# One reduction over two PSUM banks for the row maxima of a softmax, in a cross-attention and mixture-of-experts layer

## The chip, the cores and the metric

The program runs on one core of a Trainium2 chip. The metric is the device time of one execution in microseconds (us), median of three runs. The core's engines run their own instruction streams and meet at semaphores: TensorE (PE, with its weight loads shown as PEld), VectorE (DVE), ScalarE (ACT), GpSimd (POOL) and SyncE (SP), which issues DMA transfers.

## What is computed

One layer on `x` of 4 x 512 x 512 and a context of 4 x 1601 x 128, all float32: a latent cross-attention with 16 heads, then a mixture of 8 experts. Around the change only the attention matters:

```
scores = jnp.einsum('bhsr,bhlr->bhsl', q_r, k_r)      # 512 queries x 1601 keys, per batch and head
attn = jax.nn.softmax(scores, axis=-1)
ctx_c = jnp.einsum('bhsl,bld->bhsd', attn, kv_r)
```

The softmax subtracts the maximum of each row of scores. A row has 1601 scores, so it is worked on in four chunks of 402, 402, 402 and 395 columns.

## The kernel before

The attention goes through 4 batches, each a prologue (layer norm, rotary tables, the first keys) and then 16 heads; the expert part follows. The order on every engine is written out by hand: the function `head` stands once for each engine, and lists its steps for one head in a fixed order. In the same `head`, TensorE also works on the head before (its last context sums and its output projection) and on the head after (its query and keys).

A head has four row tiles of 128 queries, `t` = 0 to 3, and each row tile has four score chunks, `c` = 0 to 3. The path of one row tile:

- TensorE, `score(t, c)` (L467 and L468): two matmuls give a chunk of scores in PSUM. `score_bank` has four banks, chunk `c` is in bank `c`, and a bank is written again for the next row tile once ScalarE has taken its chunk (`exp_done`).
- VectorE, `maximum(t, c)` (L983): waits for `scores_ready` and reduces one chunk of 402 (or 395) columns to column `c` of `mx`.
- VectorE, `shift(t)` (L988): reduces the four columns of `mx` to the negated row maximum `nmax`.
- ScalarE, `exps(t)` (L745): four exponentials, one a chunk, into `e32`.
- TensorE, `turned(t, g)` (L483): transposes of `e32` into `turn_bank`, in four groups `g` of four, four, four and one. There are two turn banks, group `g` uses bank `g % 2`. So a group waits until VectorE is done with the group two before it (`e_lo`, waited for in `turn`).
- ScalarE, `turn_hi` (L673): copies the turned group into `eT_hi`; VectorE, `turn_lo` (L864, the helper `low`): subtracts that from the turned group into `eT_lo` and signals `e_lo`.
- TensorE, `context` (L504): products of `eT_hi` and `eT_lo` with the values.

The helper `low` at L864 serves many tiles, so the rows are told apart by tile. VectorE executes its list strictly in order: when it waits for a chunk of scores, all that stands behind has to wait too. For the third row tile (`t` = 2) TensorE's list reads: `score(2, 0)`, `turned(1, 0)`, `score(2, 1)`, `chain_b`, `score(2, 2)`, `turned(1, 1)`, `turned(1, 2)`, `score(2, 3)`. VectorE's list for it is quoted under the change.

Of the kernel before, what the change touches and what calls it, by code (L numbers as in the profile page):

```python
# [17 lines left out]
ALU = mybir.AluOpType  # L18
AX = mybir.AxisListType
# [12 lines left out]
CHUNKS = [(c * CH, min(CH, L + 1 - c * CH), min(CH, L - c * CH)) for c in range(4)]  # L32
# [76 lines left out]
def attention(nc, mem, sem, x, kv, w_first, w_keys, w_fold, fold_o, rope_q, rope_k, x1_dram, x1_stored,  # L109
# [61 lines left out]
    mx = sb("mx", [P, 4])  # L171
# [9 lines left out]
    score_bank = psum("score_bank", [P, 4, 512])  # L181
# [20 lines left out]
    scores_ready, max_part, nmax_ready = sem("scores_ready"), sem("max_part"), sem("nmax_ready")  # L202
# [10 lines left out]
    with nc.Block() as block:  # L213
# [648 lines left out]
        def _(dve):  # L862
            def low(out, full, high):
                return nc.vector.tensor_tensor(out, full, f32(high), ALU.subtract)  # L864
# [15 lines left out]
            def turn_lo(n, t, g):  # L880
                dve.wait_ge(e_hi, n * 16 + (4 * t + g + 1))
                half, k = t // 2, len(GROUPS[g])
                rows = P if g < 3 else LR
                cols = slice((t % 2) * P, (t % 2 + 1) * P)
                low(eT[half][1][0:rows, 4 * g:4 * g + k, cols], turn_bank[g % 2][0:rows, 0:k, :],
                    eT[half][0][0:rows, 4 * g:4 * g + k, cols]).then_inc(e_lo, 1)
# [19 lines left out]
            def keys_lo(at, i):  # L906
                dve.wait_ge(kr_hi, at.n * 2 + (i + 5))
                width = CHUNKS[2 * at.p + i][1]
                low(new_keys[1][:, 0:width], item_bank[:, 0:width], new_keys[0][:, 0:width]).then_inc(kr_lo, 1)

            def copy_o(n):
                dve.wait_ge(made_o, n + 1)
                if not (isinstance(n, int) and n == 0):
                    dve.wait_ge(wo_lo, n)
                    dve.wait_ge(o_stored, n * 16)
                nc.vector.tensor_copy(wo_in[:], turn_bank[1][:].rearrange("p k c -> p (k c)")).then_inc(copied_o, 1)

            def context_lo(n, half):
                dve.wait_ge(ctx_hi, n * 2 + (half + 1))
                cols = slice(half * HW, (half + 1) * HW)  # L920
                low(ctxT[1][:, cols], ctx_bank[:, cols], ctxT[0][:, cols]).then_inc(ctx_lo, 1)
# [23 lines left out]
            def norm(b, t):  # L945
                if t == 0:
                    dve.wait_ge(std_ready, b + 1)
                    nc.vector.reciprocal(rstd[:], std[:]).then_inc(rstd_ready, 1)
                    dve.wait_ge(rstd_ready, b + 1)
                if t >= 2:  # L950
                    dve.wait_ge(pro_turned, b * 8 + (t - 1))
                nc.vector.tensor_scalar(xn[t % 2][:], x_next[:, t, :], mv[:, t, 0:1], rstd[:, t:t + 1],
                                        ALU.subtract, ALU.mult).then_inc(xn_ready, 1)
# [7 lines left out]
            def rope_keys_products(b, first):  # L961

                dve.wait_ge(kv_loaded, b * 32 + 32)
                dve.wait_ge(rotary_in, b * 16 + 16)
                if not first:
                    dve.wait_ge(pv_done, b * 2 * H - 1)
                nc.vector.tensor_tensor(two(kv_t[:, :, 0:hc]), two(kv_in[:, :, hc:C]), trig(1, 0, fc), ALU.mult).then_inc(kv_mult, 1)
                nc.vector.tensor_tensor(two(kv_t[:, :, hc:C]), two(kv_in[:, :, 0:hc]), trig(1, fc, hc), ALU.mult).then_inc(kv_mult, 1)
                nc.vector.tensor_tensor(two(kv_r[:]), two(kv_in[:]), trig(0, 0, hc), ALU.mult).then_inc(kv_mult, 1)
# [6 lines left out]
            def head(at):  # L976
                n = at.n
                here, before, after, later = at.has(0), at.has(-1), at.has(1), at.has(2)

                def maximum(t, c):  # L980
                    if here:
                        dve.wait_ge(scores_ready, n * 16 + (4 * t + c + 1))
                        nc.vector.tensor_reduce(mx[:, c:c + 1], score_bank[:, c, 0:CHUNKS[c][2]], AX.X, ALU.max).then_inc(max_part, 1)  # L983

                def shift(t):
                    if here:
                        dve.wait_ge(max_part, n * 16 + (4 * t + 4))
                        nc.vector.tensor_reduce(nmax[:, at.p, t:t + 1], mx[:], AX.X, ALU.max, negate=True).then_inc(nmax_ready, 1)  # L988

                def turned(t, g):  # L990
                    if here:
                        turn_lo(n, t, g)

                def turned_before(g):
                    if before:
                        turn_lo(n - 1, ST - 1, g)

                maximum(0, 0)
                if later:
                    keys_lo(at, 0)  # L1000
                turned_before(0)
                turned_before(1)
                maximum(0, 1)
                maximum(0, 2)
                maximum(0, 3)
                shift(0)
                turned_before(2)
                if before:
                    context_lo(n - 1, 0)
                turned_before(3)  # L1010
                if at.h == H - 1 and at.next_batch is not None:
                    dve.wait_ge(qa_ready, n + 1)
                    pad_keys()
                if at.h == H and at.next_batch is not None:
                    norm(at.next_batch, 0)
                    norm(at.next_batch, 1)
                    rope_keys_products(at.next_batch, False)

                if before and at.fold:
                    copy_o(n - 1)  # L1020
                maximum(1, 0)
                maximum(1, 1)
                if after:
                    dve.wait_ge(qa_hi, n + 2)
                    low(qk[1][:], item_bank[:], qk[0][:]).then_inc(qa_lo, 1)
                maximum(1, 2)
                turned(0, 0)
                turned(0, 1)
                maximum(1, 3)
                if before:  # L1030
                    reciprocal(n - 1, 1 - at.p)
                shift(1)
                turned(0, 2)
                turned(0, 3)
                if after:
                    chain_rope(n + 1, 0)

                maximum(2, 0)
                maximum(2, 1)
                turned(1, 0)  # L1040
                if after:
                    chain_rope(n + 1, 1)
                turned(1, 1)
                maximum(2, 2)
                turned(1, 2)
                maximum(2, 3)
                turned(1, 3)
                if before:
                    context_lo(n - 1, 1)
                shift(2)  # L1050
                if after:
                    chain_rope(n + 1, 2)
                if before:
                    if at.h == 1:
                        dve.wait_ge(x1_loaded, at.b * 16 + 16)
                    add_output(n - 1, 1 - at.p, 0, at.h == 1)
                    add_output(n - 1, 1 - at.p, 1, at.h == 1)

                maximum(3, 0)
                turned(2, 0)  # L1060
                turned(2, 1)
                if later:
                    keys_lo(at, 1)
                maximum(3, 1)
                maximum(3, 2)
                maximum(3, 3)
                turned(2, 2)
                turned(2, 3)
                shift(3)
                if after:  # L1070
                    dve.wait_ge(qc_hi, n + 2)
                    low(qc[1 - at.p][1][:], item_bank[:], qc[1 - at.p][0][:]).then_inc(qc_lo, 1)
                if before:
                    add_output(n - 1, 1 - at.p, 2, at.h == 1)
                    add_output(n - 1, 1 - at.p, 3, at.h == 1)
                if at.h == H - 1 and at.next_batch is not None:
                    norm_stats(at.next_batch)

            def pad_keys():

                nc.vector.tensor_tensor(kv_in[:, LT - 1, :], ident[:], ident[:], ALU.subtract).then_inc(pad_ready, 1)
# [450 lines left out]
```

## Time and profile before

| | |
|---|---|
| median of 3 runs | 2733.22 us (2731.34 to 2739.01) |
| the profiled execution, its own time | 2734.92 us |
| its span in the trace | 2733.4 us |
| mean granted TensorE clock | 0.974 of full speed |
| busy share of the span: PE, PEld, DVE, ACT, POOL | 94%, 84%, 79%, 62%, 31% |
| `maximum` (L983) | 1024 instructions, 554.1 us busy |
| `shift` (L988) | 256 instructions, 36.5 us busy |

The profiled execution is one of its own, 1.70 us above the median. Its time lies 1.52 us above the span, which starts with the first instruction of the program. All stretches below are in us from the start of the span. The busy shares are means over prologues, heads and the expert part, which have different limits. An instruction's duration in the timeline overlaps the next one on its engine; the spacing of two starts is what an instruction occupies.

### The profile page before, as it was taken

How to read it: one execution, taken by the hardware profiler on the slowest of the kernel's cores; microseconds unless marked ns; L12 is line 12 of the kernel's file. 1: busy time of each engine (PE TensorE's matmuls, PEld its weight loads, DVE VectorE, ACT ScalarE, POOL GpSimd, SP SyncE). 2: the span in 40 equal slices, each digit the busy share in tenths (PEclk: the TensorE clock that was granted, in tenths of full speed). 3: DMA queues.
4: the chain of work that ended last, by engine and by line, in shares of the span. 5: the costliest groups of instructions: out<-in, count | busy, mean ns of one | idle time of the engine just before them, and what ended most of it. 6: DMA issues, size and time to landing. Idle time of an engine off the chain costs nothing. (4 is left out here: it accounts for less than half of the span.)

```text
span 2733.4 us, 47281 instructions
## 1 busy us (share of the span) xinstructions
PE 2574.9 (94%) x15572; PEld 2287.4 (84%) x15572; DVE 2158.1 (79%) x4386; ACT 1703.8 (62%) x4271; POOL 838.8 (31%) x696
## 2 busy tenths in 40 slices
PE   5999999978999999879999998799999997999997
PEld 4889899867989999769999998599999986888886
DVE  5888888867888888778888888688888877677775
ACT  3667666646676777557677666577677765344343
POOL 1334343313333333223344331233334420111111
PEclk8999999988999999989999999899999998999998
DMA  3222222121222221222221211222222223010100
GB/s 122 63 64 63 64 63 68 54 93 48 57 57 58 57 57 47 72 63 55 64 54 54 60 53 59 69 56 58 58 56 63 53 101 123 26 35 24 35 24 28
DMA packets 95464, 162.70 MB, mean 60 GB/s; under 512 B 13428, under 2 KB 56696, under 8 KB 93560
## 3 DMA queue, kind: packets, MB, share of 16 engines
q1 hardware_dynamic: 92088, 147.07, 18.9%
q0 software_dynamic: 2560, 8.39, 0.9%
q10 hardware_dynamic: 576, 4.19, 0.4%
q8 instruction: 132, 2.16, 0.3%
q14 instruction: 108, 0.88, 0.1%
HBM read 101.08 MB, written 12.58 MB: 42 GB/s over the span
## 5 line engine op out<-in xcount | busy, mean ns | idle before, releaser
L673 ACT ACTIVATE eT_hi<-turn_bank 128x512 fp32r<-128x512 f32 (+1 forms) x1024 | 485.6, 514 | 305.9 <-PE turn_bank L483 302.4
L864 DVE TENSOR_TENSOR eT_lo<-turn_bank,eT_hi 128x512 fp32r<-128x512 f32 (+1 forms) x1024 | 570.3, 583 | 121.5 <-ACT eT_hi L673 118.5
L983 DVE TENSOR_REDUCE mx<-score_bank 128x1 f32<-128x402 f32 (+1 forms) x1024 | 554.1, 566 | 101.1 <-PE score_bank L468 100.6
L745 ACT ACTIVATE e<-score_bank,nmax 128x402 f32<-128x402 f32 (+1 forms) x1024 | 592.0, 595 | 11.6 <-DVE nmax L988 11.6
L483 PE MATMUL turn_bank<-ident,e 128*128 128x128 f32 (+1 forms) x3328 | 465.5, 273 | 14.6 <-DVE eT_lo L864 13.5
L467 PE MATMUL score_bank<-kr,qc_hi 128*128 128x402 f32 (+1 forms) x1024 | 402.3, 393 | 32.6 <-DVE qc_lo L864 9.2
L483 PEld LDWEIGHTS turn_bank<-ident,e 128*128 128x128 f32 (+1 forms) x3328 | 389.0, 140 | 46.5 <-issue 11.5
L335 POOL TENSOR_TENSOR wr_lo<-wr_in,wr_hi 128x768 fp32r<-128x768 f32 x64 | 118.2, 1847 | 842.3 <-ACT wr_hi L673 842.2
L468 PE MATMUL score_bank<-kr,qc_lo 128*128 128x402 f32 (+1 forms) x1024 | 356.3, 348 | 0.0
L355 POOL TENSOR_TENSOR straight<-straight,turned_q 128x512 f32<-128x512 f32 x180 | 230.8, 1296 | 216.2 <-DVE turned_q L874 216.2
L335 POOL TENSOR_TENSOR qr_lo<-straight,qr_hi 128x512 fp32r<-128x512 f32 x188 | 241.5, 1300 | 67.5 <-ACT qr_hi L673 66.0
L467 PEld LDWEIGHTS score_bank<-kr,qc_hi 128*128 128x128 f32 x1024 | 195.8, 191 | 71.4 <-ACT e L745 36.7
L504 PEld LDWEIGHTS ctx_bank<-eT_hi,kvl_hi 128*128 128x128 f32 (+1 forms) x1664 | 216.2, 191 | 17.2 <-DVE eT_lo L864 6.7
L504 PE MATMUL ctx_bank<-eT_hi,kvl_hi 128*128 128x256 f32 (+1 forms) x1664 | 221.8, 284 | 8.2 <-DVE eT_lo L864 8.2
L1315 ACT ACTIVATE hid<-hid 128x512 f32<-128x512 f32 x128 | 80.5, 633 | 231.8 <-DVE hid L1424 231.6
L504 PEld LDWEIGHTS ctx_bank<-eT_lo,kvl_hi 128*128 128x128 f32 (+1 forms) x1664 | 216.0, 190 | 5.1
L504 PE MATMUL ctx_bank<-eT_lo,kvl_hi 128*128 128x256 f32 (+1 forms) x1664 | 220.1, 283 | 0.0
L504 PE MATMUL ctx_bank<-eT_hi,kvl_lo 128*128 128x256 f32 (+1 forms) x1664 | 217.4, 281 | 0.0
L504 PEld LDWEIGHTS ctx_bank<-eT_hi,kvl_lo 128*128 128x128 f32 (+1 forms) x1664 | 212.9, 188 | 0.0
L745 ACT ACTIVATION_READ_ACCUMULATOR e<-score_bank,nmax 128x1 f32 x1024 | 211.0, 206 | 0.0
L1237 PE MATMUL hid_bank<-ew_hi,zT_hi 128*128 128x512 f32 x512 | 208.1, 407 | 2.0 <-DVE kept_ew L1354 1.9
L468 PEld LDWEIGHTS score_bank<-kr,qc_lo 128*128 128x128 f32 x1024 | 197.3, 193 | 8.1 <-issue 3.6
(174 smaller groups left out, 4910.0 us busy)
## 6 DMA issues: line engine op xcount, KB each, us to landing
wr_in<-in_w_first SPq DMA_DIRECT2D x64, 384.0 KB, 3.4
kr<-new_keys_hi SPq DMA_DIRECT2D x168, 100.5 KB, 2.2
kr<-new_keys_lo SPq DMA_DIRECT2D x168, 100.5 KB, 2.2
wq_in<-in_w_first SPq DMA_DIRECT2D x64, 256.0 KB, 2.6
wo_in<-wo_scratch SPq DMA_DIRECT2D x48, 256.0 KB, 2.7
early_ew<-in_expert_w SPq DMA_DIRECT2D x8, 1024.0 KB, 15.7
kr<-new_keys_hi SPq DMA_DIRECT2D x56, 99.0 KB, 2.2
kr<-new_keys_lo SPq DMA_DIRECT2D x56, 99.0 KB, 2.2
```

What stands on the lines that cost most here:

```text
L335: return nc.gpsimd.tensor_tensor(out, full, f32(high), ALU.subtract)
L355: nc.gpsimd.tensor_tensor(straight[:, m, :], straight[:, m, :], turned_q[:, m, :], ALU.add).then_inc(rope_sum, 1)
L467: nc.tensor.matmul(score_bank[:, c, 0:width], q[0], k, start=True, stop=False)
L468: nc.tensor.matmul(score_bank[:, c, 0:width], q[1], k, start=False, stop=True).then_inc(scores_ready, 1)
L483: mm = nc.tensor.transpose(turn_bank[g % 2][0:rows, i, :], e32[:, lt * P:lt * P + rows], ident[:])
L504: mm = nc.tensor.matmul(out, kvl[kp][0:rows, lt, :], eT[half][ep][0:rows, lt, :], start=(part == 0 and lt == 0), stop=(part == 2 and lt == ...
L673: return nc.scalar.activation(out, in_, ACT.Copy)
L745: nc.scalar.activation(e32[:, lo:lo + width], score_bank[:, c, 0:width], ACT.Exp, bias=nmax[:, at.p, t:t + 1], accum_out=sums[:, at.p, t, ...
L864: return nc.vector.tensor_tensor(out, full, f32(high), ALU.subtract)
L983: nc.vector.tensor_reduce(mx[:, c:c + 1], score_bank[:, c, 0:CHUNKS[c][2]], AX.X, ALU.max).then_inc(max_part, 1)
L1237: nc.tensor.matmul(out_ap, w[0], xx[0], start=first, stop=False)
L1315: nc.scalar.activation(hid[e % 2][:], hid[e % 2][:], ACT.Silu).then_inc(s["act_done"], 1)
```

## The change

`maximum(t, 0)` no longer does anything. `maximum(t, 1)` waits for both chunks and reduces banks 0 and 1 with one instruction, which writes two columns of `mx`. So a row tile has three reductions of scores where it had four, and the counts of `max_part` follow.

```diff
                 def maximum(t, c):
-                    if here:
+
+                    if here and c >= 1:
                         dve.wait_ge(scores_ready, n * 16 + (4 * t + c + 1))
-                        nc.vector.tensor_reduce(mx[:, c:c + 1], score_bank[:, c, 0:CHUNKS[c][2]], AX.X, ALU.max).then_inc(max_part, 1)
+                        first = 0 if c == 1 else c
+                        nc.vector.tensor_reduce(mx[:, first:c + 1], score_bank[:, first:c + 1, 0:CHUNKS[c][2]], AX.X, ALU.max).then_inc(max_part, 1)
 
                 def shift(t):
                     if here:
-                        dve.wait_ge(max_part, n * 16 + (4 * t + 4))
+                        dve.wait_ge(max_part, n * 12 + (3 * t + 3))
```

What VectorE's list then looks like. First the third row tile of a head, from the maxima of its chunks 0 and 1 on; `eT0_lo` from `turn_bank0` are the groups 0 and 2 of the second row tile, `straight` and `turned_q` are the rotary step for the next head. Before:

```order
L983 TENSOR_REDUCE mx<-score_bank 128x1 x2
L864 TENSOR_TENSOR eT0_lo<-turn_bank0,eT0_hi 128x4x128
L871 TENSOR_TENSOR straight<-item_bank,cos_q 128x512
L874 TENSOR_TENSOR turned_q<-item_bank,sin_q 128x512
L864 TENSOR_TENSOR eT0_lo<-turn_bank1,eT0_hi 128x4x128
L983 TENSOR_REDUCE mx<-score_bank 128x1
L864 TENSOR_TENSOR eT0_lo<-turn_bank0,eT0_hi 128x4x128
```

The same place with the change:

```order
L985 TENSOR_REDUCE mx<-score_bank 128x2
L864 TENSOR_TENSOR eT0_lo<-turn_bank0,eT0_hi 128x4x128
L871 TENSOR_TENSOR straight<-item_bank,cos_q 128x512
L874 TENSOR_TENSOR turned_q<-item_bank,sin_q 128x512
L864 TENSOR_TENSOR eT0_lo<-turn_bank1,eT0_hi 128x4x128
L985 TENSOR_REDUCE mx<-score_bank 128x1
L864 TENSOR_TENSOR eT0_lo<-turn_bank0,eT0_hi 128x4x128
```

Two reductions of one column each have become one of two columns, at the place of the second; what stands behind keeps its order. The second place is VectorE's list for the fourth row tile of a head, where other work stood between the two maxima (`eT1_lo` are groups 0 and 1 of the third row tile, `new_keys_lo` the keys of a later head). Before:

```order
L983 TENSOR_REDUCE mx<-score_bank 128x1
L864 TENSOR_TENSOR eT1_lo<-turn_bank0,eT1_hi 128x4x128
L864 TENSOR_TENSOR eT1_lo<-turn_bank1,eT1_hi 128x4x128
L864 TENSOR_TENSOR new_keys_lo<-item_bank,new_keys_hi 128x402
L983 TENSOR_REDUCE mx<-score_bank 128x1 x3
```

The same place with the change:

```order
L864 TENSOR_TENSOR eT1_lo<-turn_bank0,eT1_hi 128x4x128
L864 TENSOR_TENSOR eT1_lo<-turn_bank1,eT1_hi 128x4x128
L864 TENSOR_TENSOR new_keys_lo<-item_bank,new_keys_hi 128x402
L985 TENSOR_REDUCE mx<-score_bank 128x2
L985 TENSOR_REDUCE mx<-score_bank 128x1 x2
```

The reduction of chunk 0 has moved behind the two `eT1_lo` and `new_keys_lo`. TensorE's, ScalarE's and GpSimd's lists of the attention are the same in both programs.

## Rows read from the trace of the kernel before

**Rows 1.** Page, part 1: busy us, share of the span, instructions.

```profile
PE 2574.9 (94%) x15572; PEld 2287.4 (84%) x15572; DVE 2158.1 (79%) x4386; ACT 1703.8 (62%) x4271; POOL 838.8 (31%) x696
```

**Rows 2.** Stretches: length, busy us by engine, PEclk, DMA share, GB/s.

```profile
545.30:629.00 83.70, 62.68 (x327) 51.12 (x325) 58.71 (x110) 38.32 (x89) 10.33 (x9) 0.84 0.25 83
...
1044.60:1076.60 32.00, 31.67 (x211) 29.17 (x210) 27.08 (x56) 22.70 (x62) 12.49 (x10) 1.00 0.20 55
1970.80:2002.70 31.90, 31.85 (x211) 29.37 (x210) 27.03 (x57) 22.62 (x62) 12.47 (x10) 1.00 0.22 58
```

**Rows 3.** Waits of PE over the span: us in total, times, longest us.

```profile
PE turn_bank L634 <- DVE xn L952: 23.2, 7, 11.0
...
PE turn_bank L483 <- DVE eT_lo L864: 13.5, 15, 1.4
```

**Rows 4.** Groups of DVE by form: count, busy us, mean ns, idle before.

```profile
L983 DVE TENSOR_REDUCE mx<-score_bank 128x1 f32<-128x402 f32 x768 | 421.4, 569 | 99.7 <-PE score_bank L468 99.1
...
L988 DVE TENSOR_REDUCE nmax<-mx 128x1 f32<-128x4 f32 x256 | 36.5, 143 | 2.4
...
L891 DVE TENSOR_REDUCE rsum<-sums 128x4 f32<-128x16 f32 x64 | 10.1, 158 | 0.0
...
L969 DVE TENSOR_TENSOR kv_r<-kv_in,trig_k 128x1664 f32<-128x1664 f32 x4 | 7.5, 1880 | 0.0
...
L967 DVE TENSOR_TENSOR kv_t<-kv_in,trig_k 128x832 f32<-128x832 f32 x4 | 4.1, 1017 | 0.3 <-DMA trig_k<-in_rope_k 0.3
```

**Rows 5.** Timeline of DVE, third row tile: start, us, instruction, idle before.

```profile
1058.61 0.58 DVE L983 TENSOR_REDUCE mx<-score_bank 128x1 f32<-128x402 f32 x1
1059.42 0.58 DVE L983 TENSOR_REDUCE mx<-score_bank 128x1 f32<-128x402 f32 x1 [0.23 <-PE score_bank L468]
1059.91 0.68 DVE L864 TENSOR_TENSOR eT_lo<-turn_bank,eT_hi 128x512 fp32r<-128x512 f32 x1
```

**Rows 6.** Timeline of DVE: the same reduction in other heads.

```profile
100.92 0.58 DVE L983 TENSOR_REDUCE mx<-score_bank 128x1 f32<-128x402 f32 x1 [0.23 <-PE score_bank L468]
...
2238.30 0.58 DVE L983 TENSOR_REDUCE mx<-score_bank 128x1 f32<-128x402 f32 x1 [0.38 <-PE score_bank L468]
```

**Rows 7.** Timeline of PE, groups 1 and 2 in three heads; last, another eight transposes.

```profile
69.50 1.17 PE L483 MATMUL turn_bank<-ident,e 128*128 128x128 f32 x8
...
1060.28 1.10 PE L483 MATMUL turn_bank<-ident,e 128*128 128x128 f32 x8
...
2239.68 0.63 PE L483 MATMUL turn_bank<-ident,e 128*128 128x128 f32 x4 [0.62 <-DVE eT_lo L864]
...
1020.09 1.04 PE L483 MATMUL turn_bank<-ident,e 128*128 128x128 f32 x8
```

**Rows 8.** Weight loads of L483 in three stretches: length, PEld busy us (count).

```profile
1060.57:1060.64 0.07, 0.07 (x1) 1.00 1.01 395
1060.64:1060.71 0.07, 0.00 (x0) 1.00 1.49 424
1060.71:1060.78 0.07, 0.07 (x2) 1.00 0.81 307
```

**Rows 9.** Timeline of the second row tile, PE, then DVE.

```profile
1051.37 0.35 PE L467 MATMUL score_bank<-kr,qc_hi 128*128 128x402 f32 x1
...
1051.75 0.35 PE L467 MATMUL score_bank<-kr,qc_hi 128*128 128x402 f32 x1
...
1055.26 0.71 PE L483 MATMUL turn_bank<-ident,e 128*128 128x128 f32 x5
...
1051.95 1.06 DVE L983 TENSOR_REDUCE mx<-score_bank 128x1 f32<-128x402 f32 x2 [1.41 <-PE score_bank L468]
...
1054.06 1.28 DVE L864 TENSOR_TENSOR eT_lo<-turn_bank,eT_hi 128x512 fp32r<-128x512 f32 x2
```

**Rows 10.** Timeline of DVE, then ACT: the end of the fourth row tile.

```profile
1073.36 0.14 DVE L988 TENSOR_REDUCE nmax<-mx 128x1 f32<-128x4 f32 x1
...
1074.54 0.59 ACT L745 ACTIVATE e<-score_bank,nmax 128x402 f32<-128x402 f32 x1
```

## The prediction

> **What bounds the kernel now.** I read the page's busy shares first: TensorE is busy for 94% of the span and VectorE for 79% [rows 1]. These are means, so the stretch table comes next, cut at single heads. In it the reader is to see a TensorE with no room: in a head of the second batch and one of the fourth it is busy 31.67 of 32.00 and 31.85 of 31.90 us, at a granted clock of 1.00, with VectorE at 27.08 and 27.03 us, some 85% [rows 2]. The stretch with a batch's end and the next prologue is another matter: TensorE is busy 62.68 of 83.70 us at a clock of 0.84 [rows 2], and the longest of TensorE's waits, 23.2 us for `xn`, belongs there [rows 3]. The end of a batch and a prologue have no row maxima. So in the heads, where all 256 row tiles are, TensorE sets the time. VectorE saving work gains nothing there by itself; VectorE being late costs at once, wherever TensorE meets it without slack.
>
> So the question is where TensorE meets VectorE. The list of waits shows `turned` (L483) waiting for `eT_lo`, 13.5 us in 15 places [rows 3]. That is only what left the array visibly idle, so I went to the timeline of one head. In the third row tile VectorE reduces chunk 0 at 1058.61, stands idle for 0.23 us until chunk 1 is there, reduces it from 1059.42, and then makes `eT_lo` of group 0 of the second row tile from 1059.91, done at 1059.91 + 0.68 = 1060.59 [rows 5]. TensorE's group 2 needs the turn bank of group 0, so it needs exactly that `eT_lo`. Its eight transposes of groups 1 and 2 take 1.10 us there; eight transposes elsewhere, where nobody is waited for, take 1.04 [rows 7]. And the weight loads of L483, which otherwise follow one another, stop between 1060.64 and 1060.71 [rows 8]. TensorE already waits there, for a moment: the first load after the wait comes at 1060.71, some 0.12 after `eT_lo` ends. The first head shows it more (1.17 us), and the last as an open wait of 0.62 us [rows 7]. The transposes of group 2 start 0.145 to 0.147 us after the end of `eT_lo` in all 64 heads, first and last included [rows 7]. A delay that never varies is a wait, not a coincidence. The slack at this place is zero.
>
> **The change part by part.**
>
> *The fused reduction.* The trace has no reduction over two banks. One of 402 columns takes 569 ns, one of four columns 143, so a column costs (569 - 143) / 398 = 1.07 ns; the long operations give (1880 - 1017) / 832 = 1.04 ns [rows 4]. The extra 402 columns cost 0.42 to 0.43 us. Writing two results instead of one is nearly free: 16 columns into four results take 158 ns against 143 for four columns into one, and 12 columns alone are 12.5 [rows 4]. I take 0.569 + 0.42 = 0.99 us. What the step from one bank to the next costs no row shows. Bounds: 0.95 from below, where the second bank streams a tenth faster than any row here; 1.14 from above, two whole reductions of 0.569 laid end to end.
>
> *What is saved.* Two reductions in a row start 0.49 us apart though each takes 0.57 (1.06 us for two, [rows 9]), so the second one occupies 0.49; fused it occupies 0.42. That is 0.07 us of VectorE per row tile, 256 x 0.07 = 18 us. VectorE is not the bound, so this is worth nothing in the heads. One rule of the Trainium skill (Perfetto Trace Analysis, Optimizing Scalar/DVE Operations) is cut for this choice: grouping into larger operations helps throughput if the engine is saturated, and where it is not saturated but makes others wait, breaking instructions up lets work finish sooner. Its figure of about 125 ns of overhead per VectorE operation on PSUM would make the saving an estimated 32 us of VectorE time instead of 18; the trace has the smaller figure. By the second half of the rule this change goes the wrong way, and the trace shows both its conditions, a VectorE at 85% and a TensorE that waits for it.
>
> *Third row tile.* The fused instruction cannot start before chunk 1 is there, at 1059.42, just where the second reduction started. In 60 of the 64 heads VectorE is idle before that second reduction, 0.23 us in the second head of the program and 0.38 in the last [rows 6]; in the other four there is next to no idle time, but the second reduction starts as the chunk comes. So the reduction of chunk 0, which was done while chunk 1 was being computed, comes after it now. `eT_lo` starts 0.99 - 0.57 = 0.42 later. TensorE has no slack at that wait, so group 2, and with it all that TensorE does afterwards, is 0.42 us later. Little can be given back later in the head, since TensorE has no more than 0.05 to 0.33 us of idle time there to lose [rows 2], and its other waits are for results that follow its own work and so come later too. 64 heads x 0.42 = 26.9 us.
>
> *Second row tile.* VectorE waits 1.41 us for chunk 0 there, and chunk 1 comes 1051.75 - 1051.37 = 0.38 later. Two reductions end 1.06 after chunk 0, the fused one 0.38 + 0.99 = 1.37 after it, 0.31 later [rows 9]. Behind it stand `qk_lo`, one more reduction and `eT_lo` of groups 0 and 1, done at 1054.06 + 1.28 = 1055.34. The single transpose of group 3 waits for the second of these; it follows the four of group 2, which begin at 1055.26 and take 4 x 0.11, so it comes at 1055.70 [rows 9]. The margin is 0.36 and shrinks to 0.05. If that wait needs the 0.12 to 0.147 us seen in the third row tile, TensorE loses up to 0.1 per head here, 6 us in all. The transpose of group 3 loads fewer columns, which speaks for less. I take zero and keep 6 us for the range.
>
> *First and fourth row tile.* Other work stood between the two maxima there, so the fused one takes 0.42 more where it stands, late in the row tile. In the fourth, `shift(3)` begins at 1073.36 and the exponentials that need it at 1074.54 [rows 10], a cover of over a microsecond against 0.43 us. In the first, VectorE's idle 1.41 us before the second row tile swallows the delay [rows 9]. Nothing.
>
> *The counts.* The waits of `shift` count to three a row tile instead of four; that changes a number, not work.
>
> The sum, against the profiled execution: 2734.92 + 26.9 = 2761.8 us. The median lies 1.70 under that execution, so the forecast is **2760 us**, about 1.0% slower.
>
> **Rivals.** About 0.3%, 8 us, is what a measurement of this kernel can tell from no change.
>
> *The saved overhead is a gain (faster).* If VectorE's throughput set the pace of the heads, its 18 us would come off: 2715 us. For it: TensorE does wait for VectorE, and VectorE has the most instructions after TensorE. Against: that wait is for one result at one time, and VectorE is idle before it. It decides where TensorE's idle time in a head is well above the saving of 4 x 0.07 = 0.28 us; the heads have 0.05 and 0.33 [rows 2]. By the grouping half of the Trainium skill's rule one would expect this one. 0.03.
>
> *The delay is swallowed (no change).* If the fused reduction cost under 0.70 us, or TensorE made up 0.3 of the 0.42 us later in the head, under 8 us would be left: 2733 to 2741. For it: some heads have 0.33 us of idle TensorE time, which could be lost instead [rows 2]. Against: half of the heads, at 0.33 us each, give back only 11 us, and 16 us stay; and no row of VectorE streams 402 columns in 0.13 us. 0.07.
>
> *The fused reduction costs two (slower still).* At 1.14 us the third row tile costs 64 x 0.57 = 36 us and the second 0.15 more, so its margin of 0.36 is gone: (0.31 + 0.15) - 0.36 = 0.10, or 0.2 with the wait's own time, 6 to 13 us. Together 42 to 49 us, 2775 to 2782. For it: a bank step that no row shows. Against: short and long operations have nearly the same slope, 1.07 and 1.04 ns a column [rows 4]. 0.07.
>
> *The clock drops (slower still).* Stretches with long waits have a lower granted clock, 0.84 [rows 2]. A head with 0.42 us more of idle TensorE should not get there: the head with 0.33 us of it has 1.00. If it did in some heads, one at 0.84 would take 32 / 0.84 - 32 = 6 us more, and ten of them 60 us: 2820. 0.02.
>
> My own forecast has the remaining 0.81. The range: from below, a delay of 0.38 (0.95 - 0.57) in 64 heads with 5 us given back, 2733 + 24 - 5 = 2752; from above, 27 us, 6 us from the second row tile and half of the way to two whole passes, 2733 + 33 + 6 = 2772. **2752 to 2772.** Slower by over 0.3%: 0.90, same 0.07, faster 0.03.
>
> **What would show it.** In the changed kernel's profile: 256 reductions of 128x2 at 0.97 to 1.01 us and 768 of one column; VectorE's idle time before the fused one longer than before, in the third row tile from about 0.23 to 0.8 us; an open wait of some 0.4 us of `turned` (L483) for `eT_lo` in the third row tile of each head, so 64 places in the list of waits where there were 15; the two heads above at 32.4 and 32.3 us, at a clock of 1.00; the prologues and the expert part unchanged. I am wrong if the reduction of two banks is much off 0.99 us, if group 2 does not wait, or if it does and the heads are no longer.

## The result, and the profile after

The change makes the kernel slower: 2758.89 us (median of 4 runs, 2756.45 to 2764.11) against 2733.62 us (4 runs), a ratio of 1.0092 with a 95% interval of 1.0071 to 1.0113, or 25 us. The forecast was 2760 us in a range of 2752 to 2772. The profiled execution has a span of 2758.5 us.

The page of the changed kernel, part 1, answers to [rows 1]:

```profile
PE 2580.1 (94%) x15572; PEld 2279.8 (83%) x15572; DVE 2126.7 (77%) x4130; ACT 1716.5 (62%) x4271; POOL 837.6 (30%) x696
```

VectorE has 256 instructions fewer and is busy 2158.1 - 2126.7 = 31 us less. It did save what a fusion can save, and the program still became longer. The groups of VectorE by form (count, busy us, mean ns, idle time before) answer to [rows 4]:

```profile
L985 DVE TENSOR_REDUCE mx<-score_bank 128x2 f32<-128x804 f32 x256 | 253.3, 990 | 137.0 <-PE score_bank L468 136.4
...
L985 DVE TENSOR_REDUCE mx<-score_bank 128x1 f32<-128x402 f32 x256 | 144.7, 565 | 1.0 <-PE score_bank L468 1.0
L985 DVE TENSOR_REDUCE mx<-score_bank 128x1 f32<-128x395 f32 x256 | 142.6, 557 | 0.0
```

The fused reduction takes 0.990 us, as estimated. Its idle time, 137 us, is more than the 99.7 us of the 402-column reductions of before: VectorE does less and waits more. The timeline of VectorE and then of TensorE (start, us, instruction, idle before) in the third row tile of the head that [rows 5] shows:

```profile
1070.20 0.99 DVE L985 TENSOR_REDUCE mx<-score_bank 128x2 f32<-128x804 f32 x1 [0.84 <-PE score_bank L468]
1071.11 0.68 DVE L864 TENSOR_TENSOR eT_lo<-turn_bank,eT_hi 128x512 fp32r<-128x512 f32 x1
...
1071.05 0.60 PE L483 MATMUL turn_bank<-ident,e 128*128 128x128 f32 x4
1071.93 0.63 PE L483 MATMUL turn_bank<-ident,e 128*128 128x128 f32 x4 [0.28 <-DVE eT_lo L864]
1072.32 0.43 PE L467 MATMUL score_bank<-kr,qc_hi 128*128 128x396 f32 x1
```

VectorE is idle for 0.84 us until chunk 1 is there; before, the reduction of chunk 0 filled most of that. `eT_lo` starts 0.91 us after the fused reduction, where it started 0.49 after the single one: 0.42 later. It ends at 1071.79, and group 2 of TensorE starts at 1071.93, 0.14 us after that, the delay it had in every head before (0.146 us is the mean of all 64 heads in both kernels). The eight transposes that ran together in 1.10 us [rows 7] now stand as two groups of four with an open gap of 0.28 us. The rest of the 0.42 does not show as a gap, because matmuls overlap and their ends are modelled in the profile, so the gap alone would have given too small a price; the starts give it in full. The list of TensorE's waits (us in total, times, longest us) answers to [rows 3]:

```profile
PE turn_bank L483 <- DVE eT_lo L864: 33.1, 75, 1.4
PE turn_bank L634 <- DVE xn L952: 23.0, 7, 11.0
```

The 15 places have become 75, and 13.5 us have become 33.1: the place is now in the list for all 64 heads, where only the last head of each batch had it; the prologue's wait for `xn` is as it was. The stretch table of the changed kernel (length, busy us by engine, PEclk, DMA share, GB/s), cut at the first scores of a head, has the end of a batch and two heads:

```profile
549.57:632.15 82.58, 60.42 (x327) 49.48 (x327) 57.24 (x107) 39.50 (x93) 10.34 (x9) 0.86 0.26 87
1054.28:1086.92 32.64, 32.06 (x210) 29.33 (x211) 26.80 (x52) 23.10 (x64) 12.46 (x10) 1.00 0.20 54
2023.45:2055.79 32.34, 32.03 (x211) 29.34 (x211) 26.54 (x52) 22.86 (x62) 12.47 (x10) 1.00 0.20 55
```

The same stretches of the kernel before, cut in the same way:

```profile
544.15:627.17 83.02, 62.01 (x326) 50.29 (x326) 58.03 (x111) 39.47 (x93) 10.33 (x9) 0.85 0.26 87
1043.53:1075.70 32.17, 31.84 (x210) 29.38 (x211) 27.25 (x56) 22.87 (x64) 12.49 (x10) 1.00 0.20 55
2001.54:2033.42 31.88, 31.83 (x211) 29.40 (x211) 27.03 (x56) 22.63 (x62) 12.52 (x10) 1.00 0.22 56
```

The two heads are 0.47 and 0.46 us longer, at a clock of 1.00 in both kernels. The end of a batch is not longer. Over all 60 heads that another head of the same batch follows, cut in this way, the mean is 0.43 us and the sum 25.8 us: the whole loss lies inside the heads. Of the 0.43, 0.41 lies between the start of group 1 and that of the products behind group 2; from there to the last output projection no stretch differs by more than 0.01.

### The profile page after: what moved, and what is told of

Read it like the earlier page. It is cut to its first block and busy times, and to the rows that moved or that the text cites. A ratio compares the mean times of both kernels' runs of the same rounds, so it can differ in the third digit from the quotient of the medians.

```text
span 2758.5 us, 47153 instructions
## 1 busy us (share of the span) xinstructions
PE 2580.1 (94%) x15572; PEld 2279.8 (83%) x15572; DVE 2126.7 (77%) x4130; ACT 1716.5 (62%) x4271; POOL 837.6 (30%) x696
## 5 line engine op out<-in xcount | busy, mean ns | idle before, releaser
L673 ACT ACTIVATE eT_hi<-turn_bank 128x512 fp32r<-128x512 f32 (+1 forms) x1024 | 491.8, 515 | 313.1 <-PE turn_bank L483 309.7
L985 DVE TENSOR_REDUCE mx<-score_bank 128x2 f32<-128x804 f32 (+2 forms) x768 | 519.8, 704 | 138.0 <-PE score_bank L468 137.4
L483 PE MATMUL turn_bank<-ident,e 128*128 128x128 f32 (+1 forms) x3328 | 473.8, 274 | 34.2 <-DVE eT_lo L864 33.1
L483 PEld LDWEIGHTS turn_bank<-ident,e 128*128 128x128 f32 (+1 forms) x3328 | 390.6, 140 | 75.2 <-issue 43.0
```

Source lines behind the costliest of these rows:

```text
L483: mm = nc.tensor.transpose(turn_bank[g % 2][0:rows, i, :], e32[:, lt * P:lt * P + rows], ident[:])
L673: return nc.scalar.activation(out, in_, ACT.Copy)
L985: nc.vector.tensor_reduce(mx[:, first:c + 1], score_bank[:, first:c + 1, 0:CHUNKS[c][2]], AX.X, ALU.max).then_inc(max_part, 1)
```

## The experiments

Theory: the fused reduction delays one result of VectorE, `eT_lo` of group 0, by the time it takes beyond a single reduction, and only in the third row tile of each head does TensorE meet that delay without slack. Main rival: fusing over two banks has a price of its own, wherever it stands.

**Only the third row tile fused.** Against the kernel before; `...` stands for lines left out, here and below.

```diff
                 def maximum(t, c):
-                    if here:
+                    joined = t in (2,)
+                    if here and (c >= 1 or not joined):
                         dve.wait_ge(scores_ready, n * 16 + (4 * t + c + 1))
+                        first = 0 if c == 1 and joined else c
...
-                        dve.wait_ge(max_part, n * 16 + (4 * t + 4))
+                        dve.wait_ge(max_part, n * 15 + (4, 8, 11, 15)[t])
```

> Only the third row tile has the reduction over two banks, the other three keep their four reductions. Theory (one late eT_lo in the third row tile): all of the loss stays, 64 heads x 0.42 us = 27 us, ratio to the kernel before 1.0098, and TensorE's waits of turned for eT_lo stay at some 75 places. Rival (each fused reduction costs the same wherever it stands, 25 us over four row tiles): a quarter, 6 us, 1.002.

Measured: 2759.26 us, ratio 1.0093 (1.0076 to 1.011). TensorE's waits of `turned` for `eT_lo` stand at 75 places here too:

```profile
PE turn_bank L483 <- DVE eT_lo L864: 31.7, 75, 1.4
```

Within the noise, all of the loss is in this row tile.

**The other three row tiles fused.** Against the run above.

```diff
-                    joined = t in (2,)
+                    joined = t in (0, 1, 3)
...
-                        dve.wait_ge(max_part, n * 15 + (4, 8, 11, 15)[t])
+                        dve.wait_ge(max_part, n * 13 + (3, 6, 10, 13)[t])
```

> The first, second and fourth row tiles have the reduction over two banks, the third keeps two. Theory: no loss, 1.000, with at most 6 us (1.002) from the narrow margin of the second row tile; TensorE's waits for eT_lo in 15 places as before. Rival (same cost in each row tile): three quarters of 25 us, 1.007.

Measured: 2736.16 us, ratio 1.0006 (0.9997 to 1.0016): no loss that can be told. The list of TensorE's waits is back at 15 places:

```profile
PE turn_bank L483 <- DVE eT_lo L864: 14.7, 15, 1.4
```

So 64 of the fused reductions carry the loss and the other 192 cost 4 us at most, by where they stand. The narrow margin of the second row tile, for which the forecast kept up to 6 us, is among those 4.

**Nothing fused, but both reductions late.** Against the kernel before. In the third row tile the reduction of chunk 0 waits for chunk 1 and both run then.

```diff
                 def maximum(t, c):
-                    if here:
+                    late = t == 2 and c < 2
+                    if here and not (late and c == 0):
                         dve.wait_ge(scores_ready, n * 16 + (4 * t + c + 1))
-                        nc.vector.tensor_reduce(mx[:, c:c + 1], score_bank[:, c, 0:CHUNKS[c][2]], AX.X, ALU.max).then_inc(max_part, 1)
+                        for k in ((0, 1) if late else (c,)):
+                            nc.vector.tensor_reduce(mx[:, k:k + 1], score_bank[:, k, 0:CHUNKS[k][2]], AX.X, ALU.max).then_inc(max_part, 1)
```

> Nothing fused: in the third row tile the reduction of chunk 0 waits for chunk 1 too, and the two then run one after the other. Theory: eT_lo comes one spacing of two reductions, 0.49 us, later than before, 64 x 0.49 = 31 us, 1.0115, more than with the fused one. Rival (reading two banks with one instruction is what costs): no change, 1.000.

Measured: 2764.53 us, ratio 1.0115 (1.0098 to 1.0132), 31 us, the expected ratio; that the last digit agrees is chance. Its timeline of VectorE, third row tile:

```profile
1072.35 1.06 DVE L985 TENSOR_REDUCE mx<-score_bank 128x1 f32<-128x402 f32 x2 [0.81 <-PE score_bank L468]
1073.32 0.68 DVE L864 TENSOR_TENSOR eT_lo<-turn_bank,eT_hi 128x512 fp32r<-128x512 f32 x1
```

`eT_lo` starts 0.97 us after chunk 1 is there. Without any fusion the loss is there, and larger: the fastest of these four runs, 2762.29 us, is above the slowest with the third row tile fused, 2761.91. The fusion itself is the better of the two; what costs is that the work on chunk 0 now waits for chunk 1.

**The fused reduction made shorter.** As changed, with only part of the columns of each bank in the third row tile; the other columns are left out of that maximum. First 201 columns:

```diff
-                        nc.vector.tensor_reduce(mx[:, first:c + 1], score_bank[:, first:c + 1, 0:CHUNKS[c][2]], AX.X, ALU.max).then_inc(max_part, 1)
+                        nc.vector.tensor_reduce(mx[:, first:c + 1], score_bank[:, first:c + 1, 0:CH // 2 if t == 2 and c == 1 else CHUNKS[c][2]], AX.X, ALU.max).then_inc(max_part, 1)
```

> As changed, but the fused reduction of the third row tile reads only 201 columns of each bank (the others are left out of that maximum). It should take about 0.57 us, as the single reduction did. Theory (the loss is the time that the instruction takes behind chunk 1): back to the kernel before, 1.000. Rival (reading two banks, or one wait for two chunks, costs whatever the length): stays near 1.009.

Then 301 columns in the same place:

> The same with 301 columns of each bank, which should take about 0.57 + 200 x 1.04 ns = 0.78 us, 0.21 us longer than the single reduction. Theory: half of the loss, 64 x 0.21 = 13 us, 1.005. Rival: 1.009.

Measured: 2734.59 us, ratio 1.0004 (0.9993 to 1.0015), with 201; 2748.44 us, 1.0057 (1.0039 to 1.0074), with 301. The groups of VectorE by form, the row of the third row tile in the first kernel and then in the second:

```profile
L985 DVE TENSOR_REDUCE mx<-score_bank 128x2 f32<-128x402 f32 x64 | 36.9, 576 | 54.1 <-PE score_bank L468 54.1
```

```profile
L985 DVE TENSOR_REDUCE mx<-score_bank 128x2 f32<-128x602 f32 x64 | 50.2, 785 | 54.1 <-PE score_bank L468 54.1
```

Two banks, two results and 402 columns take 576 ns, what a reduction of one bank takes there (0.58 in [rows 5]). So neither the bank step nor the second result costs anything that shows, nor does the wait for both chunks (4 us at most, by the interval). With 785 - 576 = 209 ns more, 64 x 0.209 = 13 us were due and 15.6 us (11 to 20) came. Together with the other runs: 0 us late gives 0, 0.21 gives 16, 0.42 gives 25, 0.49 gives 31. With 0.21 the list of TensorE's waits has only 15 places, as before, though group 2 still starts 0.146 us after its `eT_lo` in all 64 heads: this wait shows in the starts alone.

**`eT_lo` moved ahead of the fused reduction.** As changed, with one line of VectorE's list moved.

```diff
                 maximum(2, 0)
-                maximum(2, 1)
                 turned(1, 0)
+                maximum(2, 1)
```

> As changed, all four row tiles fused, but in the third row tile eT_lo of group 0 stands ahead of the fused reduction. Theory (the cost is what stands behind the instruction, not the instruction): the wait of group 2 goes; the fused reduction then holds up the rotary step and eT_lo of group 1 by about 0.7 us instead, which leaves the transpose of group 3 about 0.03 us to spare, so 0 to 8 us over the kernel before, 1.000 to 1.003. Rival (the two-bank instruction is dear in itself, or its wait for both chunks is): 1.009 as changed.

Measured: 2769.72 us, ratio 1.0129 (1.0112 to 1.0146), worse than the change, and outside both expectations. The output projection in the kernel before, for comparison:

```profile
1063.68 0.39 PE L399 MATMUL item_bank<-qk_hi,wr_lo 128*128 128x512 f32 x1
1063.91 0.40 PE L397 MATMUL turn_bank<-wo_hi,ctxT_hi 128*128 128x512 f32 x1
1064.14 0.39 PE L398 MATMUL turn_bank<-wo_lo,ctxT_hi 128*128 128x512 f32 x1
```

The run's timeline of TensorE and then of VectorE, third row tile:

```profile
1075.39 1.03 PE L483 MATMUL turn_bank<-ident,e 128*128 128x128 f32 x8
...
1078.24 0.32 PE L483 MATMUL turn_bank<-ident,e 128*65 128x128 f32 x1
...
1078.89 0.40 PE L399 MATMUL item_bank<-qk_hi,wr_lo 128*128 128x512 f32 x1
1079.41 0.47 PE L397 MATMUL turn_bank<-wo_hi,ctxT_hi 128*128 128x512 f32 x1
...
1074.80 0.69 DVE L864 TENSOR_TENSOR eT_lo<-turn_bank,eT_hi 128x512 fp32r<-128x512 f32 x1 [1.10 <-ACT eT_hi L673]
1075.40 0.98 DVE L985 TENSOR_REDUCE mx<-score_bank 128x2 f32<-128x804 f32 x1
...
1077.50 0.68 DVE L864 TENSOR_TENSOR eT_lo<-turn_bank,eT_hi 128x512 fp32r<-128x512 f32 x1
...
1078.58 0.68 DVE L864 TENSOR_TENSOR eT_lo<-turn_bank,eT_hi 128x512 fp32r<-128x512 f32 x1
```

The part that was sure did come: the eight transposes take 1.03 us, less than before the change, and group 2 waits for nothing. What the expectation overlooked stands up to 4 us further on. VectorE has no idle time between this place and the end of the row tile, so all of it is late, by more than in the change, since VectorE stands idle for 1.10 us for `eT_hi` first. The output projection (`project(0)`, L397) writes the turn bank of group 2, so it needs `eT_lo` of group 2, which ends at 1079.26; it starts 0.15 us after that and 0.52 us after the matmul ahead of it, where 0.23 is usual, and its next follows after 0.30: 0.36 us lost. That alone would be 23 us and not the 35 measured. Two more places wait: the single transpose of group 3 at 1078.24, 0.06 us after its `eT_lo` ends (1077.50 + 0.68), and the projection in the fourth row tile, which starts 0.31 us after the matmul ahead of it (1089.51 after 1089.20). A head inside a batch is 0.56 us longer on average, and 64 x 0.56 = 36 us. The wait has moved to the next places where TensorE needs VectorE.

**The wait of group 2 covered.** As changed, with one line of TensorE's list moved, so that TensorE has other work while it would wait.

```diff
                 turned(1, 1)
-                turned(1, 2)
                 score(2, 3)
+                turned(1, 2)
```

> As changed, but on TensorE score(2, 3) goes ahead of group 2 of turned(1), which gives the wait 0.37 us of other work. Theory: the wait of group 2 shrinks to 0.05 to 0.1 us; but VectorE is still 0.42 us late, and the output projection at the end of the row tile needs eT_lo of group 2, done at 1063.47 in the trace before, with some 0.3 us of slack, so a wait of 0.1 to 0.2 us appears there: 6 to 16 us in all, 1.002 to 1.006, about half of the loss. Rival (only this one place matters): 1.000 to 1.001.

The same reordering in the kernel before, nothing fused:

> The kernel before with the same reordering on TensorE, nothing fused. Theory: only the short wait of 0.03 to 0.07 us a head can go, 2 to 4 us, 0.9985 to 0.9995. Rival (the reordering itself gains or loses, which would spoil the reading of the run above): more than 0.3% either way.

Measured: 2752.78 us, ratio 1.0067 (1.0052 to 1.0082), for the first, and 2729.01 us, 0.9982 (0.9974 to 0.9991), for the second. Covered, the change still loses 1.0067 / 0.9982, some 0.85%, against the kernel it should be compared with. Timeline of TensorE, the covered change, third row tile and then the fourth:

```profile
1068.64 0.34 PE L468 MATMUL score_bank<-kr,qc_lo 128*128 128x396 f32 x1
1068.90 0.63 PE L483 MATMUL turn_bank<-ident,e 128*128 128x128 f32 x4
...
1071.46 0.40 PE L399 MATMUL item_bank<-qk_hi,wr_lo 128*128 128x512 f32 x1
1071.77 0.47 PE L397 MATMUL turn_bank<-wo_hi,ctxT_hi 128*128 128x512 f32 x1
1072.08 0.40 PE L398 MATMUL turn_bank<-wo_lo,ctxT_hi 128*128 128x512 f32 x1
...
1081.56 0.39 PE L399 MATMUL item_bank<-qr_hi,wr_lo 128*128 128x512 f32 x1
1081.88 0.47 PE L397 MATMUL turn_bank<-wo_hi,ctxT_hi 128*128 128x512 f32 x1
1082.19 0.40 PE L398 MATMUL turn_bank<-wo_lo,ctxT_hi 128*128 128x512 f32 x1
```

Timeline of TensorE, the kernel before with the same reordering:

```profile
1060.72 0.34 PE L468 MATMUL score_bank<-kr,qc_lo 128*128 128x396 f32 x1
1060.90 0.60 PE L483 MATMUL turn_bank<-ident,e 128*128 128x128 f32 x4
```

Group 2 follows the scores after 0.26 us instead of 0.18, so 0.08 of the 0.42 us is still waited for there. The two projections that wait for `eT_lo`, in the third and in the fourth row tile, start 0.31 and 0.32 us after the matmul ahead of them and are followed after 0.31 by their next, where 0.23 is usual: 0.16 and 0.17 us. All three readers start 0.146 us after their `eT_lo` in the middle one of the heads, the distance of a wait; in the kernel before the two projections have 0.44 and 0.64. The delay did not go away when its first meeting place was covered; most of it was spread over three. A head inside a batch is 0.33 us longer on average than in the reordered kernel before, so part of the 0.41 us is given back. The fourth row tile's place was not in the expectation, and its upper end of 1.006 was just passed by the measured value, not by its interval. That about half of the loss would be left was wrong: against the reordered kernel before, nine tenths are.

The reordered kernel before is the fastest of all here, 4.8 us faster than the kernel before (2 to 7 by the interval, where 2 to 4 were expected).

## Why the prediction was right, point by point

- *TensorE bounds the heads, and VectorE's saving is worth nothing.* Right. VectorE is busy 31 us less and the time is 25 us longer; with the other three row tiles fused alone, nothing changes (1.0006). The forecast reckoned 18 us of saved busy time, at 0.07 us a row tile. That is what two adjoining reductions save; where idle time or other work followed the reduction of chunk 0, its whole 0.57 us goes and 0.42 comes, 0.15 saved. This term was too small, and worth nothing either way.
- *The size of the fused reduction.* Right: 0.990 us against the 0.99 worked out from the slope of [rows 4]. The bank step, whose cost no row had shown, is free: 576 ns for 402 columns over two banks.
- *Third row tile: 0.42 us in each of 64 heads with no slack.* Right, and shown three ways: this row tile alone carries the whole loss (1.0093), the loss follows the length of the instruction, and it is there without any fusion when the work is merely late (1.0115). The sign that TensorE was already waiting, eight transposes in 1.10 instead of 1.04 us [rows 7], was small but true: covering it gains 4.8 us in the kernel before. By the starts in the trace that is 0.04 us in the middle one of the heads inside a batch, and some 0.4 at group 2 in the last head of each batch, where the wait was open. Two signs were off in size: the open wait is 0.28 us and not some 0.4, and the list has 75 places and not 64, as 11 of its 15 lay elsewhere.
- *The sum.* 26.9 us forecast, 25 measured (19 to 31 by the interval). "Little can be given back" held for the change. The heads of the two tables grew by 0.47 and 0.46 us, the mean of the 60 heads inside a batch by 0.43.
- *Second row tile, zero taken and 6 us kept.* Right to take little: 1.0006 for the three other row tiles, up to 1.0016 by its interval, is 4 us at most. The margin of group 3, 0.36 us, shrinks to 0.11 in the middle one of the heads and not to 0.05, and this transpose needs less than the forecast feared: 0.055 us after its `eT_lo`, where it does wait (the run that moved `eT_lo`).
- *First and fourth row tile, nothing.* Right by the same run, but in the fourth with luck. The forecast checked `shift(3)` there, and not the output projection `project(2)`, which needs an `eT_lo` that stands behind the fused reduction. Its distance falls from 0.64 to 0.22 us in the middle one of the heads, and at 0.146 it waits: 0.07 us were left.
- *The clock.* No drop: 1.00 in both heads. That the delay could be swallowed, or that fusing costs two passes, is excluded by the timeline.
- *By the rule of the Trainium skill* (Perfetto Trace Analysis, Optimizing Scalar/DVE Operations) that grouping can pay on a saturated engine and that breaking up may let work finish sooner where an unsaturated one makes others wait, the runs agree with the second half: two separate reductions, the first in VectorE's idle time, in the third row tile, are some 0.9% faster than one (the run with that row tile alone fused).

What the forecast did not have, because the change did not need it, came out of the run that moved `eT_lo` and the covered one: the single wait hid further ones behind it. While group 2 waits, TensorE falls as far behind as VectorE, and the projections find their `eT_lo` ready. Take the wait away and they do not.

## What to carry to other kernels

Joining two reductions makes the first wait for the second's input, and where the engine had idle time between them, all that stands behind comes later by what the joined one takes beyond the second alone (here 0.99 - 0.57 = 0.42 us). That is the price in full where a reader of it has no slack (25 us here), and nothing where the slack is larger. Before joining, read what stands behind the later of the two in the engine's list, and how much slack its reader has; a reader that starts at the same distance after it in every head, even without a visible gap, has none. When such a wait is covered or moved, look for the next place where the two engines meet before counting the gain.

## What was not expected of the hardware

A reduction over two PSUM banks into two results costs 576 ns for 402 columns in all, the same as one of 402 columns in one bank at the same place, and 785 and 990 ns for 602 and 804: one slope, (990 - 576) / 402 = 1.03 ns a column, with no step at the bank's end.
